# New orders for the opening pairs of a LoRA linear kernel, and for the adds and stores of its last pair

### Which function is being tuned?

```python
# x: (128, 64, 1024), ids: (128,), base_weight: (1024, 1024), base_bias: (1024,)
# lora_A_w: (32, 16, 1024), lora_B_w: (32, 1024, 16)
result = jnp.einsum('bsd,od->bso', x, base_weight) + base_bias
A = lora_A_w[adapter_ids]
Bw = lora_B_w[adapter_ids]
h = jnp.einsum('bsd,brd->bsr', x, A)
lora_out = jnp.einsum('bsr,bor->bso', h, Bw)
x = x + (result + lora_out)
```

### Which lines change?

1. **SP**: for pair 0 the A loads of both tiles, then the B loads, then x of pair 1, and only then the bias rows. For pairs 2 to 4 the A loads stand ahead of the write of the pair before (A of pair 2 before `write_b(1)`, A of pair 3 before `write_b(2)`), and both adapters of pair 4 stand ahead of `write_b(3)`. In the last pair the two stores are exchanged.
2. **POOL**: the first `difference` waits until both chunks of the third table are made.
3. **ACT and DVE**: the lists for pairs 0 to 3 are written in another order. Every operation is still there; VectorE gains one memset of `s1` at its start and a wait on its own `xl_ready`.
4. **PE, start**: 18 matmuls of 512 columns on the memset `s1`, whose result is not used; they wait for the memset and for the first transposed x. The first group of `right_group` no longer goes by single panels of 128 columns, but waits for two panels and uses 256 columns as the other groups do.
5. **PE, plain pairs**: the wait for `xh`, and for the results of the pair before, is per tile; the two LoRA products of pair 0 stand later in pair 1 (after tile 1's right half has its high parts, and after all of the right half).
6. **PE and DVE, last pair**: `lora(31, 1)` stands ahead of the last block product (that of s4), and VectorE adds tile 1's results ahead of the right half of tile 0.

The diff, cut to its core:

```diff
+FILLERS = 18
...
             sp.wait_ge(ids_step, 4)
-            load_adapters(0, 0, True)
-            load_adapters(0, 1, True)
+            chosen = [[adapters(0, t) for t in range(2)]]
+            for t in range(2):
+                load_a(0, t, chosen[0][t], True)
+            for t in range(2):
+                load_b(0, t, chosen[0][t], True)
+            load_x(1, 0)
+            load_x(1, 1)
             sp.wait_ge(bias_split, 2)
...
-                store(p, b, 0)
-                store(p, b, 1)
+                for t in (0, 1) if one_more else (1, 0):
+                    store(p, b, t)
...
+            pool.wait_ge(t3_ready, 2)
             difference(PLAIN, PLAIN % 2, None)
...
-            def one_panel(n):
-
-                pe.wait_ge(w_high_ready, n + 1)
-                for k in range(KT):
-                    multiply(right[0][:, P * n:P * n + P], xh[:, 0, 0, k, :],
-                             wh[:, k, H2_AT + P * n:H2_AT + P * n + P], first=n == 0 and k == 0)
...
-            def plain_pair(p, b, at_right):
-
-                pe.wait_ge(xh_ready, 2 * p + 2)
-                if p > 1:
-                    pe.wait_ge(first_ready, p - 1)
-                    pe.wait_ge(second_ready, p - 1)
-                plain_right_high(p, b, 0)
-                at_right(0)
-                plain_right_low(p, 0)
-                at_right(1)
-                plain_right_high(p, b, 1)
-                plain_right_low(p, 1)
+            def plain_pair(p, b, after_right_high, after_right):
+
+                for t in range(2):
+                    pe.wait_ge(xh_ready, 2 * p + t + 1)
+                    if p > 1:
+                        pe.wait_ge((first_ready, second_ready)[t], p - 1)
+                    plain_right_high(p, b, t)
+                    if t == 1:
+                        after_right_high()
+                    plain_right_low(p, t)
+                after_right()
...
+            pe.wait_ge(s1_filled, 1)
+            pe.wait_ge(x_is_turned, 1)
+            for _ in range(FILLERS):
+                multiply(prod[0][:, :], s1[:, 0, :], s1[:, 0:HALF // P, :], first=True, last=True)
             pe.wait_ge(xh_ready, 1)
             right_group(0, 0)
...
-            plain_pair(1, 1, lambda t: lora(0, t))
-            plain_pair(2, 0, lambda t: None)
+            plain_pair(1, 1, lambda: lora(0, 0), lambda: lora(0, 1))
+            plain_pair(2, 0, lambda: None, lambda: None)
...
                 lora(p, 0)
+                if not one_more:
+                    lora(p, 1)
                 pe.wait_ge(s4_ready, seven)
                 product_into(right[0][:, :], s4).then_inc(right_done, 1)
-                lora(p, 1)
+                if one_more:
+                    lora(p, 1)
```

More of the change, by code:

```diff
@@ L164, in lora_residual @@
         warm_zeroed = sem("warm_zeroed")
+        s1_filled = sem("s1_filled")
         ident_ready = sem("ident_ready")
@@ L320, in _ @@
                                  bias_parts[:, half, :].bitcast(F32)).then_inc(bias_moved, 16)
[L321 to L325, removed]
+            chosen.append([adapters(1, t) for t in range(2)])
+            load_a(1, 0, chosen[1][0])
+            load_a(1, 1, chosen[1][1])
             sp.wait_ge(bias_moved, 64)
@@ L328, in _ @@
             write_b(0, 1, True)
-            load_b(1, 0, chosen[0])
-            load_b(1, 1, chosen[1])
+            load_b(1, 0, chosen[1][0])
+            load_b(1, 1, chosen[1][1])
             read_b(0, 0, True)
@@ L334, in _ @@
             load_x(2, 1)
+            chosen.append([adapters(2, t) for t in range(2)])
+            load_a(2, 0, chosen[2][0])
+            load_a(2, 1, chosen[2][1])
             write_b(1, 0)
             write_b(1, 1)
+            load_b(2, 0, chosen[2][0])
+            load_b(2, 1, chosen[2][1])
             read_b(1, 0)
@@ L340, in _ @@
             store(0, 0, 1)
-            load_adapters(2, 0)
-            load_adapters(2, 1)
             load_x(3, 0)
             load_x(3, 1)
+            chosen.append([adapters(3, t) for t in range(2)])
             store(1, 1, 0)
             store(1, 1, 1)
+            load_a(3, 0, chosen[3][0])
+            load_a(3, 1, chosen[3][1])
             write_b(2, 0)
             write_b(2, 1)
-            load_adapters(3, 0)
-            load_adapters(3, 1)
+            load_b(3, 0, chosen[3][0])
+            load_b(3, 1, chosen[3][1])
             read_b(2, 0)
@@ L354, in _ @@
             load_x(4, 1)
+            load_adapters(4, 0)
+            load_adapters(4, 1)
             write_b(3, 0)
             write_b(3, 1)
-            load_adapters(4, 0)
-            load_adapters(4, 1)
             store(2, 0, 0)
@@ L543, in _ @@
             high_w(7)
+            keep_h_low(0, 0)
+            high_b(0, 0, True)
+            high_b(0, 1, True)
+            high_x(1, 1, 0, False)
+            high_x(1, 1, 1, False)
             act.wait_ge(own_ready, 5)
             act.wait_ge(ones_set, 1)
-            keep_h_low(0, 0)
             high_h(0, 0)
-            high_x(1, 1, 0, False)
-            high_b(0, 0, True)
-            high_b(0, 1, True)
+            keep_h_low(0, 1)
             spread_rest(0, 0)
-            high_x(1, 1, 1, False)
-            keep_h_low(0, 1)
             high_h(0, 1)
@@ L557, in _ @@
             high_a(1, 1)
+            high_b(1, 0)
+            high_b(1, 1)
             keep_first(0, 0)
             keep_second(0, 0)
-            high_b(1, 0)
-            high_b(1, 1)
             high_x(2, 0, 0)
@@ L678, in plain_main @@
                 return low
-            def one_panel(n):
-                pe.wait_ge(w_high_ready, n + 1)
-                for k in range(KT):
-                    multiply(right[0][:, P * n:P * n + P], xh[:, 0, 0, k, :],
-                             wh[:, k, H2_AT + P * n:H2_AT + P * n + P], first=n == 0 and k == 0)
-                pe.wait_ge(xl_ready, 1)
-                for k in range(KT):
-                    multiply(right[0][:, P * n:P * n + P], xl[:, 0, k, :], wh[:, k, H2_AT + P * n:H2_AT + P * n + P])
             def right_group(t, g):
@@ L693, in right_group @@
                 high = slice(H2_AT + cols.start, H2_AT + cols.stop)
[L694 to L703, removed]
+                pe.wait_ge(w_high_ready, 2 * g + 2)
+                for k in range(KT):
+                    multiply(right[t][:, cols], xh[:, 0, t, k, :], wh[:, k, high], first=g == 0 and k == 0)
+                pe.wait_ge(xl_ready, t + 1)
+                for k in range(KT):
+                    multiply(right[t][:, cols], xl[:, t, k, :], wh[:, k, high])
                 pe.wait_ge(w_ready, 2 * g + 2)
@@ L945, in fourth_table @@
                                         t2[:, chunks[c]].bitcast(F32), ALU.subtract).then_inc(t4_ready, 1)
+            nc.vector.memset(s1[:, :, :].bitcast(F32), 1.0).then_inc(s1_filled, 1)
             turn_x(0, 0, True)
@@ L973, in _ @@
             low_w(7)
-            turn_x(1, 0)
-            turn_h(0, 0)
             turn_b(0, 0, True)
             turn_b(0, 1, True)
+            turn_x(1, 0)
+            turn_x(1, 1)
+            low_b(0, 0, True)
+            low_b(0, 1, True)
+            turn_h(0, 0)
+            low_x(1, 1, 0)
             dve.wait_ge(own_ready, 5)
             low_h(0, 0)
[L980 to L983, removed]
             turn_h(0, 1)
@@ L988, in _ @@
             turn_a(1, 1)
-            first_table(0)
             low_a(1, 0)
             low_a(1, 1)
+            first_table(0)
             turn_b(1, 0)
@@ L999, in _ @@
             turn_x(2, 1)
+            turn_h(1, 0)
             second_table(1)
-            turn_h(1, 0)
-            fourth_table(0)
             low_h(1, 0)
             turn_h(1, 1)
-            fourth_table(1)
+            fourth_table(0)
             low_h(1, 1)
-            low_x(2, 0, 0)
             turn_a(2, 0)
             turn_a(2, 1)
+            low_x(2, 0, 0)
+            fourth_table(1)
             low_x(2, 0, 1)
@@ L1014, in _ @@
             turn_b(2, 1)
+            dve.wait_ge(xl_ready, 6)
+            turn_x(3, 0)
+            turn_x(3, 1)
             low_b(2, 0)
             low_b(2, 1)
-            turn_x(3, 0)
-            turn_x(3, 1)
             sums(3, 1, False)
@@ L1023, in _ @@
             turn_a(3, 0)
+            turn_a(3, 1)
             low_h(2, 0)
-            turn_a(3, 1)
+            turn_h(2, 1)
             turn_b(3, 0)
-            turn_h(2, 1)
             turn_b(3, 1)
             low_h(2, 1)
-            low_x(3, 1, 0)
             low_a(3, 0)
             low_a(3, 1)
-            low_x(3, 1, 1)
             low_b(3, 0)
             low_b(3, 1)
+            low_x(3, 1, 0)
+            low_x(3, 1, 1)
             dve.wait_ge(xl_ready, 8)
@@ L1082, in one_pair @@
                     low_a(p + 1, 1)
-                dve.wait_ge(right_done, p + 1)
-                add_into(0, b, RIGHT, right[0][:, :]).then_inc(first_ready, 1)
+                if one_more:
+                    dve.wait_ge(right_done, p + 1)
```

(1 more changed line is left out.)

### What does the profiler show before the change?

How to read it: one execution, slowest core, us unless ns; L and a number is a source line. 1 busy time by engine, 2 the same in 40 slices (tenths; PEclk the granted TensorE clock), 3 DMA queues, 4 the chain that set the end, 5 groups by cost and what they waited for, 6 DMA issues and landing times.

```text
span 742.4 us, 14666 instructions
## 1 busy us (share of the span) xinstructions
PE 718.5 (97%) x4168; PEld 644.8 (87%) x4168; DVE 551.1 (74%) x1013; ACT 356.2 (48%) x1175; POOL 156.6 (21%) x111
## 2 busy tenths in 40 slices
PE   3999996999999999999999999999999999999997
PEld 3979985999888899988899988889998889999886
DVE  4988857778877777887777887777788777788752
ACT  3366445454455545445545445554544554544543
POOL 5300221212222121222121222212122212122210
PEclk9999998999999999999999999999999999999999
DMA  9756647566765556666556576555767655666431
GB/s 205 168 182 190 194 145 218 164 183 173 204 194 171 166 151 193 188 199 184 171 158 178 174 205 195 171 167 148 198 184 200 185 169 161 175 176 203 144 128 57
DMA packets 124006, 130.33 MB, mean 176 GB/s; under 512 B 13393, under 2 KB 107602, under 8 KB 123986
## 3 DMA queue, kind: packets, MB, share of 16 engines
q1 hardware_dynamic: 123986, 130.10, 61.6%
HBM read 79.70 MB, written 50.33 MB: 175 GB/s over the span
## 4 chain that ended last, share of the span: by engine, by line
PE 90%; DVE 3%; ACT 2%; SPq 2%; DMA 1%; issue 1%; POOL 0%; DVEq 0%; ACTq 0%
PE prod L618 28%; PE right L618 26%; PE main L618 18%; PE edge L618 17%; ACT h_stat L500 1%; DVE t L939 1%; DMA w_raw<-in_L_cond_base_weight 1%; DMA b_raw<-in_L_cond_lora_B_w 0%; DVE s L847 0%; SPq L271 0%; SPq L262 0%; DMA b_moving<-b_bounce 0%; SPq L246 0%; DVE s L841 0%; DVE xl L832 0%
## 5 line engine op out<-in xcount | busy, mean ns | idle before, releaser
L618 PE MATMUL prod<-t,s 128*128 128x512 f32 x696 | 162.7, 389 | 0.0
L618 PEld LDWEIGHTS prod<-t,s 128*128 128x128 f32 x696 | 130.6, 188 | 27.5 <-DVE res L1046 0.4
L451 POOL TENSOR_TENSOR s<-xl,s 128x1024 fp32r<-128x1024 f32 x29 | 69.7, 2404 | 399.9 <-PE right L618 388.9
L618 PE MATMUL right<-wh,xh 128*128 128x512 f32 (+2 forms) x520 | 122.5, 388 | 11.6 <-ACT wh L513 11.6
L618 PEld LDWEIGHTS right<-wh,xh 128*128 128x128 f32 x520 | 96.1, 194 | 28.7 <-issue 11.6
L500 ACT CAST h_stat<-h_high 32x32 fp32r<-32x32 f32 x512 | 110.4, 216 | 7.2
L442 POOL TENSOR_TENSOR s<-xh 128x1024 fp32r<-128x1024 f32 x29 | 71.1, 2453 | 146.6 <-PE prod L618 93.7
L490 ACT COPY h_low<-edge 128x32 f32<-128x32 f32 x64 | 11.8, 185 | 145.5 <-PE edge L618 145.1
L823 DVE STREAM_TRANSPOSE x_turned<-x_raw 128x1024 f32<-128x1024 f32 x64 | 75.7, 1218 | 5.3 <-DMA x_raw<-in_x 5.3
L618 PE MATMUL edge<-wh,xh 128*128 128x288 f32 (+1 forms) x512 | 78.9, 296 | 0.0
L470 ACT CAST xh<-x_turned 128x1024 fp32r<-128x1024 f32 x64 | 67.4, 1053 | 21.7 <-DVE x_turned L823 19.5
(11 more groups left out here) (87 smaller groups left out, 1061.3 us busy)
## 6 DMA issues: line engine op xcount, KB each, us to landing
x_raw<-in_x SPq DMA_DIRECT2D x256, 128.0 KB, 3.3
out<-res SPq DMA_DIRECT2D x64, 512.0 KB, 3.0
b_moving<-b_bounce SPq DMA_DIRECT2D x192, 128.0 KB, 3.1
b_bounce<-b_split SPq DMA_DIRECT2D x64, 256.0 KB, 2.3
a_raw<-in_L_cond_lora_A_w SPq DMA_DIRECT2D x128, 64.0 KB
b_raw<-in_L_cond_lora_B_w SPq DMA_DIRECT2D x128, 64.0 KB, 1.9
w_raw<-in_L_cond_base_weight SPq DMA_DIRECT2D x16, 128.0 KB, 3.9
w_raw<-in_L_cond_base_weight SPq DMA_DIRECT2D x8, 256.0 KB, 8.2
```

The lines of the kernel that those rows point to most:

```text
L451: nc.gpsimd.tensor_tensor(s4[:, :, :], xl[:, 0].bitcast(F32), s2[:, :, :].bitcast(F32), ALU.subtract).then_inc(s4_ready, 1)
L618: return nc.tensor.matmul(bank, stationary, moving, start=first, stop=last, skip_group_check=True)
```

### What were the times without the change?

| | before |
|---|---|
| time, median of 3 runs | 743.91 us (743.29 to 744.13) |
| the profiled execution's own time | 744.22 us |
| its span | 742.4 us |
| between span and time | 1.82 us |
| TensorE busy with matmuls | 718.5 us (97% of the span) |
| VectorE, ScalarE, GpSimd busy | 551.1, 356.2, 156.6 us |
| mean granted TensorE clock | 0.994 |

### Did it help?

Faster: a run takes 1.5% less time than it did.

The changed kernel takes 732.38 us (median, 731.65 to 732.86) against 743.6 us for the kernel before in the same comparison: the ratio is 0.9848 with a 95% interval of 0.9831 to 0.9865. The profiled execution took 732.86 us, with a span of 731.0 against 742.4 us. The forecast was 732.7 us, with a span of 731.2.

A forecast was written before the change was run, and what follows sets the result against it. TensorE, 97% busy, was taken as the bound. Pair 4 beginning 10.5 us earlier plus 0.7 us in the last pair gave 11.2 us: span 731.2, time 732.7 us; forecast range 731.3 to 734.4, wider range 731.0 to 737.0.

The forecast's parts named there:

- The positions forecast for TensorE: Pair 1's LoRA product at 63.0 us, pair 3's begin at 91.0, its LoRA product at 110.5, pair 4's begin at 113.3.
- The gap of pair 3: Ahead of pair 3's LoRA product: 5.65 us, from pair 4's adapter loads queued behind `write_b(3)`; forecast to go.
- The low clock behind the gap: From pair 3's LoRA product to pair 4: 2.8 us forecast against 4.4 before, since no gap means no fall.
- POOL's wait: Pair 2: s3 waits for the third table, so VectorE's s2 runs without it; 2.1 us of VectorE freed, cost nothing.
- rival 2: POOL takes pair 3's s4 ahead of VectorE's second low x; fourth product 2.4 us later, 735.1 us; chance 0.12.
- The head: Up to pair 1: fillers and merged first group gain between 2.0 and −1.4 us at the second group; 2.0 taken.
- Rival 1: The clock falls again in the waits between 12 and 22.6 us, costing 5.0 us; about 736.8 us; chance 0.13.
- rival 4: The low clock level holds on from 22.6 us; up to pair 1's LoRA product gives 760 us; chance 0.04.
- The wait of 0.9 ahead of pair 1's product: TensorE wants pair 1's LoRA product at 62.1 us, `h_stat` is ready at 63.0; slack for anything late ahead.
- Pair 3's fourth product: Wanted at 96.4 us, when VectorE's u2 is ready too: just in time.
- The last pair: Moving the LoRA product ahead of the last block product ends the last add 0.7 us earlier (bounds 0 to 0.8).
- pair 1's idle 1.35 us: TensorE idle ahead of pair 1's begin at 44.04 us; forecast gone, with pair 1 beginning at 40.7.

The follow-up runs named there:

- the one edit of SP's list: Kernel before, with both adapter loads of pair 4 ahead of the write of pair 3's B in SP's list: 736.02 us against 743.41, ratio 0.9894.
- the last run above: Changed kernel with pair 1's h chain and B transfers moved earlier, and VectorE's low x of pair 3 ahead of its low A: 731.33 us against 732.31.
- the head alone: Kernel before with only the fillers and the merged first group: 744.52 us against 742.86, ratio 1.0014.
- the run with SP's edit undone: Changed kernel with pair 4's adapter loads put back behind the write of pair 3's B in SP's list: 736.45 us, 4.1 more.
- the run with the early h chain: Changed kernel with pair 1's chain to `h_stat` moved ahead of pair 2's x on VectorE and ScalarE: 732.42 us, no change.
- the run where pair 3 begins at 89.34 instead of 91.00: Changed kernel with pair 1's h chain moved earlier and SP's `write_b(1)` and `read_b(1)` ahead of pair 2's A and B loads: 731.79 us.

### Why was the prediction right, and where its steps missed?

- **The sum.** 11.2 us were forecast and 11.45 found. The positions forecast for TensorE were 63.0, 91.0, 110.5 and 113.3; they are 63.06, 91.00, 110.19 and 112.99. The steps behind them held, but an agreement within a tenth of a us is partly luck: in the second profile of the changed kernel, with a span of 730.2 us, the first, second and fourth are 62.25, 90.19 and 112.18. The new lists of ScalarE and VectorE, SP's order for pairs 0 to 2 and TensorE's waits per tile were not run alone; what they give is read from the positions only.
- **The gap of pair 3** was named rightly, and its cause is shown from both sides: the one edit of SP's list gives 7.4 us alone, and costs 4.1 when undone. The low clock behind the gap went with it, as forecast.
- **POOL's wait** was forecast to free 2.1 us of VectorE at no cost. The run without it shows s2 at 3.30 again and 1.8 us of time lost. The rule of the Trainium skill that rival 2 named ("SBUF — State Buffer", section on the two separate sides: who starts first keeps the shared port for the whole instruction) agrees with the rows: `h_rest`, begun at 83.12 while POOL's s3 ran, ends at 84.59, and the s3 at 84.54. At pair 3's s4 it was VectorE that began first in the changed kernel: its two low x run without a gap from 90.89 to 93.24, and the s4 starts at 92.19. So rival 2 did not happen there. It did in the last run above, where POOL began first and VectorE's low x took 2.75 us, at no cost.
- **The head: the step that was mis-sized** is "I take 2.0, since the fillers are the densest work the engine has had by then". The second group came 2.6 us earlier, 0.5 of which are panels that landed sooner in this execution (the fourth panel's cast starts at 20.91 instead of 21.44), and it starts when that cast ends, as forecast. But less hangs on the fillers than the bounds of 2.0 and −1.4 say. Without them the first eights do take 1.9 us, yet the group is 1.6 us earlier than before as well, since its eights are at 1.12 from 21.08 on, where before the change the slow ones went on to 23.68. So the fillers bring 1.0 of the 2.6 us, and none of the time, as the wait ahead of pair 1's LoRA product takes it up. No part of the head reaches the time except through pair 1's x, since the head alone gains nothing.
- **Rival 1 and the rule behind it.** The bursts between 14.2 and 22 us, with waits of 0.9, 0.3 and 0.9 between them, all ran at 1.1 to 1.2 us per eight, and so did those behind them, so neither rival 1 nor rival 4 happened. The Trainium skill, "TensorE: Matmul & The Clock Gate", section on HAM oscillation, tells of waits for transfers of some 3 to 5 us between bursts that let the clock fall again. The waits here are shorter, so the prediction stretched that rule in holding it against the forecast: no fall shows behind them, and one does behind the 2.16 us wait of the run with SP's edit undone.
- **The wait of 0.9 ahead of pair 1's product** was 1.35, since TensorE came at 61.7, not 62.1. Its cause was told only in part: I named `h_stat`, but `b_moved` stands within 0.25 us of it, as the run with the early h chain shows. That the wait is slack was right in kind and size: 36 fillers vanish in it, 54 come through with 3.7.
- **Pair 3's fourth product**, "just in time", shows no wait in the changed kernel, and one of 0.21 us in the run where pair 3 begins at 89.34 instead of 91.00.
- **The last pair** was forecast at 0.7 and is 0.68 by the trace; the timing can't confirm it.
- **A slip in the reading:** pair 1's idle 1.35 us is named among three losses that "are no waits". It is a wait, for `xh`; no sum changes by it.

### What carries over to other kernels?

In a kernel whose bound engine is nearly always busy, look for the one place where a transfer that others need is queued behind a wait that it does not share: here two lines in a list of issues were worth 7.4 of 11.2 us. Work each engine's list forward to the next place where the bound engine waits for two things, and name both, since removing one shows nothing. Earliness won ahead of such a place is slack, not time, and so is what fillers bring there.

### What did the runs show that I had not expected?

- The slow stretch at the start was not equally long. Before the change, with eights of 128 columns from 11.62 us on, eights of 256 columns still took 1.91 us at 20.30; without fillers, with eights of 256 columns from 14.47 on, they took 1.12 from 21.08 on. The granted clock reads 1.00 in both stretches, so that the slowness there is read from the durations alone. Why one lasted longer, and whether the eights of 128 columns were slow for the same reason as those of 256, was not tried.
- Behind 2.16 us of waiting, in the run with SP's edit undone, came a stretch of 4 us at a granted clock of 0.58. Behind the longer wait of 2.78 us ahead of pair 1, in the profiled execution of the head alone, the next eight took 2.11 us, near the usual 2.0, and the granted clock from 42 to 46 us is 1.00. What tells the two apart was not tried.
